# Late spectra on other array columns, 16-bit openers and unused matmuls in the recurrence of an eight-core kernel

## The chip, the cores and the metric

The kernel runs on the 8 cores of one Trainium2 chip, two dies of four cores. Every core runs the same program on its own 4 of 32 samples, with no exchange in the phase of this change. The metric is the device time in microseconds of the slowest core, as the median of the runs.

## The reference, cut to what matters

Six layers run one after the other on x of shape (32, 32, 32, 64), 1024 tokens of 64 channels a sample. The change is in the fourth, a recurrence over the tokens; beside it the kernel prepares filters for the sixth, a causal convolution by spectra.

```python
def _L2_ffn_ref(x, W, V, gamma, beta):            # x: (32, 1024, 64)
    Wx = jnp.einsum('bti,hi->bth', x, W)
    ...                                            # batch norm over all tokens
    def step(yt, wx_t):
        yt = jax.nn.sigmoid(wx_t + yt @ V.T)
        return (yt, yt)
    _, ys = jax.lax.scan(step, y0, jnp.swapaxes(Wx, 0, 1))
...
def _stu_conv(phi, u, n):                          # sixth layer
    Vf = jnp.fft.rfft(phi, n=n, axis=0)
    Uf_p = jnp.fft.rfft(u, n=n, axis=1)
    U_plus = jnp.fft.irfft(Vf[None, :, :, None] * Uf_p[:, :, None, :], n=n, axis=1)[:, :sl]
```

## The kernel before, in words

The phase is `recurrence_phase`. The 1024 tokens of a sample are cut into 64 chunks of 16 steps, and all chunks of 4 samples advance together, as if each started from a guess; a second sweep of the same 16 steps starts each chunk from the end of the one before, and a test compares the two (a serial path, not taken here, stands behind it). So there are 32 steps, n = 0 to 31. A step has two groups g of 128 columns (4 samples, 32 chunks). TensorE adds V y to a bank of accumulators (L1738: 64 rows, 64 columns, 128 moving columns, 32-bit), ScalarE takes tanh of it (L1781), and this y is the moving operand of the group's next step. A bank holds four steps (a "quad") of a group. VectorE puts the normalised Wx into it ahead of time (`fill`, L1830), so that the matmul accumulates onto it; for that the bank has to have been written once by TensorE (`opened`, L1674: an identity with Wx as the moving operand, 512 columns of 32 bits, whose values are overwritten by the fill). Each 32-bit matmul shows as two records of load and matmul.

Ahead of the steps, small matmuls (L1680 to L1683) give the sums for the normalisation, and the squares (L1689) follow the first two openers in TensorE's queue; VectorE and one GpSimd instruction turn them into scale and shift, then the fills start.

In the gaps of the steps TensorE prepares the sixth layer. Spectra of 8 blocks i: for each half of the frequencies one or two matmuls of 128 rows, 64 columns, 128 moving columns (L1698, L1699), half 0 into the output's partitions 0 to 63 and half 1 into 64 to 127, and a single top frequency (L1703, L1704) with half 0. Blocks 0 to 2 are made before step 0, blocks 3 to 7 in steps 0 to 9, a half a step, after both groups' z. ScalarE or VectorE copies them out (`take_spectra`, L1645 and L1646). From step 10 on the top-frequency filters (`top_frequency`, L1708: 64 rows, 64 columns, 8 moving columns) are made, 2 or 3 a step of 64 in all, and the rest after step 31. Then comes a matmul that counts the verdict (L1754), the block's end, and the causal attention phase, whose first matmuls are L2078 and L2069.

Everything is ordered by hand: each engine runs its list in order and waits on semaphores (`z0`, `z1`, `y0`, `y1`, `filled`, `spectrum`, `early_taken`, `late_taken`).

Of the kernel before, what the change touches and what calls it, by code (L numbers as in the profile page):

```python
# [12 lines left out]
F32 = mybir.dt.float32  # L13
BF16 = mybir.dt.bfloat16
# [7 lines left out]
OWN = ALL // CORES  # L22
SIDE = 32
T = SIDE * SIDE
C = 64
P = 128
# [16 lines left out]
NF = 128  # L43
# [1527 lines left out]
def recurrence_phase(nc, d, wx, gram, states, w, causal, gauss):  # L1571
# [14 lines left out]
    QUADS = 2 * STEPS // QUAD  # L1586
    SEQ = 512 // OWN
    TOLERANCE = 2.0 ** -20
    BATCHES = ((0, 3), (3, 6), (6, NBLK))
    EARLY = BATCHES[0][1]  # L1590
    PITCH = 144
    with ExitStack() as ctx:
        sems = ctx.enter_context(Semaphores(nc))

        def sb(name, shape, dt=F32):
            return ctx.enter_context(nc.sbuf_tensor("r_" + name, shape, dt))

        def sem(name):
            return sems.new(f"r_{name}")


        z = [[ctx.enter_context(nc.psum_tensor(f"r_z{g}{k}", [C, OWN, GCH, QUAD], F32)) for k in range(2)] for g in range(GROUPS)]
        small = ctx.enter_context(nc.psum_tensor("r_small", [P, 512], F32))
        spare = [ctx.enter_context(nc.psum_tensor(f"r_spare{k}", [P, 512], F32)) for k in range(2)]
        tops = ctx.enter_context(nc.psum_tensor("r_tops", [C, C, NBLK], F32))
# [5 lines left out]
        minus_half = sb("minus_half", [P, 1])  # L1611

        y = [[sb(f"y{w}{g}", [C, STEPS, OWN, GCH]) for g in range(GROUPS)] for w in range(2)]
        y_start = sb("y_start", [C, OWN, GCH])
        ends = sb("ends", [C, OWN, CHUNKS + 1])
        gap = sb("gap", [C, GROUPS, OWN, GCH])
# [3 lines left out]

        dve_chain = sem("dve_chain")
        S = {n: sem(n) for n in """half ones row_sum moments product squares v_scaled var rstd scaled start opened0 opened1 filled0 filled1 z0 z1 y0 y1
            judged counted verdict act_states z_seq y_seq seq_copied spectrum early_taken late_taken top cleared""".split()}
# [4 lines left out]
        def place(i):  # L1628

            nth = [i < hi for _, hi in BATCHES].index(True)  # L1630
            return (*spare, small)[nth], (i - BATCHES[nth][0]) * PITCH

        def ended(g):
            return ends[:, :, 1 + g * GCH:1 + (g + 1) * GCH]
# [6 lines left out]
        def take_spectra(copy, nth):  # L1641

            lo, hi = BATCHES[nth]
            bank = (*spare, small)[nth][:, 0:(hi - lo) * PITCH].rearrange("p (i f) -> p i f", f=PITCH)
            copy(w.psi_top[:, lo:hi].unsqueeze(2), bank[0:ROWS_F, :, NF:NF + 1])  # L1645
            return copy(w.psi[:, :, lo:hi, :], bank[:, :, 0:NF].rearrange("p i (f r) -> p r i f", r=2))  # L1646

        @block.sync
        def _(sp):
# [6 lines left out]
        @block.gpsimd  # L1656
        def _(pool):
            pool.memset(ones.ap(), 1.0).then_inc(S["ones"], 1)
            pool.memset(minus_half.ap(), -0.5).then_inc(S["half"], 1)
            pool.wait_ge(S["half"], 1)  # L1660

            pool.memset(y_start.ap(), -1.0).then_inc(S["start"], 1)
            pool.memset(ends[:, :, 0:1], -1.0).then_inc(S["start"], 1)
            pool.wait_ge(S["var"], 1)
            pool.tensor_tensor(st[:, 8:9], st[:, 7:8], minus_half.ap(), ALU.pow).then_inc(S["rstd"], 1)
            for n, (place, value) in enumerate(causal.fills):
                pool.memset(place, value).then_inc(S["cleared"], 1)
                pool.wait_ge(S["cleared"], n + 1)

        @block.tensor  # L1670
        def _(pe):
            def opened(g, k):

                pe.matmul(z[g][k].ap().rearrange("p b c s -> p (b c s)"), ident[:, 0:C], wx[:, 0, 0:512], start=True, stop=True)\  # L1674
                    .then_inc(S[f"opened{k}"], 1)

            pe.wait_ge(S["ones"], 1)
# [4 lines left out]
            for half in range(2):  # L1682
                t = pe.matmul(small[half * C:(half + 1) * C, 2:3], w_t.ap(), gram[:, C:C + 1], start=True, stop=True)  # L1683
            t.then_inc(S["moments"], 1)
            for g in range(GROUPS):
                opened(g, 0)
            pe.wait_ge(S["product"], 1)
# [4 lines left out]
            def spectrum(i, half):  # L1692

                bank, at = place(i)
                cols = slice(half * NF, (half + 1) * NF)
                rows = slice(half * ROWS_F, (half + 1) * ROWS_F)
                if i:
                    pe.matmul(bank[rows, at:at + NF], w.phis[:, i - 1, :], w.basis[:, 0, cols], start=True, stop=False)  # L1698
                t = pe.matmul(bank[rows, at:at + NF], w.phis[:, i, :], w.basis[:, 1, cols], start=(i == 0), stop=True)  # L1699
                if half == 0:  # L1700
                    at = bank[0:ROWS_F, at + NF:at + NF + 1]
                    if i:
                        pe.matmul(at, w.phis[:, i - 1, :], w.basis[:, 0, 2 * NF:], start=True, stop=False)  # L1703
                    t = pe.matmul(at, w.phis[:, i, :], w.basis[:, 1, 2 * NF:], start=(i == 0), stop=True)  # L1704
                t.then_inc(S["spectrum"], 1)
# [6 lines left out]
            for g in range(GROUPS):  # L1712
                opened(g, 1)
            for i in range(EARLY):
                for half in range(2):
                    spectrum(i, half)
            pe.wait_ge(S["v_scaled"], 1)
            pe.wait_ge(S["start"], 2)

            FIRST_TOP = 10  # L1720
            tops_made = 0
            for sweep in range(2):
                for s in range(STEPS):
                    n = sweep * STEPS + s
                    for g in range(GROUPS):
                        if s % QUAD == 0:
                            pe.wait_ge(S[f"filled{g}"], 2 * (n // QUAD) + 2)
                        if s:

                            pe.wait_ge(S[f"y{g}"], n)  # L1730
                            prev = y[sweep][g][:, s - 1]
                        elif sweep:

                            pe.wait_ge(S[f"y{g}"], n)
                            prev = ends[:, :, g * GCH:(g + 1) * GCH]
                        else:
                            prev = y_start.ap()
                        pe.matmul(z[g][n // QUAD % 2][:, :, :, s % QUAD], v_t[0:C, 0:C], prev, start=False, stop=False,  # L1738
                                  skip_group_check=True).then_inc(S[f"z{g}"], 1)
                    if n < 2 * (NBLK - EARLY):  # L1740
# [31 lines left out]

        @block.scalar
        def _(act):
            act.wait_ge(S["spectrum"], 2 * EARLY)
            take_spectra(act.copy, 0).then_inc(S["early_taken"], 1)
# [10 lines left out]
            act.copy(w.filt_top.ap(), tops.ap().rearrange("p e i -> p i e"))  # L1787
            act.wait_ge(S["verdict"], 1)
            with act.If(act.value_load(apart[0:1, 0:1]) > 0):
                for t in range(T):  # L1790
                    k, s = t // SEQ % 2, t % SEQ
                    act.wait_ge(S["z_seq"], t + 1)
                    if s == 0 and t >= 2 * SEQ:
                        act.wait_ge(S["seq_copied"], t // SEQ - 1)
                    act.activation(y_seq[k][:, s], z_seq[k][:, :, s], ACT.Tanh).then_inc(S["y_seq"], 1)
            act.nop()

        @block.vector
        def _(dve):
# [33 lines left out]
            def take_late(nth):  # L1833
                dve.wait_ge(S["spectrum"], 2 * BATCHES[nth][1])
                take_spectra(dve.tensor_copy, nth).then_inc(S["late_taken"], 1)
# [1216 lines left out]
```

## Time and profile before

| | |
|---|---|
| median of 3 runs | 1789.06 us (1788.41 to 1792.53) |
| profiled execution | 1807.24 us |
| span of its slowest core, 4 | 1805.4 us |
| spans of the 8 cores | 1783.4 to 1805.4 us |
| recurrence on core 4, first matmul to verdict | 1322.7 to 1374.7 us |
| TensorE busy, whole span | 1669.9 us, 92% |

Times in the rows are microseconds from the core's first instruction. PE is TensorE's matmul, PEld its weight load, DVE VectorE, ACT ScalarE, POOL GpSimd, SP SyncE. A line of the timeline merges neighbouring instructions of one kind: start, time from the first's start to the last's end, engine, line, tiles, shape, count, and in brackets the idle time before it and what ended it. A matmul's record holds its way through the array as well, so the starts of successive records tell the rate. The granted clock is 1.00 at 2.4 GHz and 0.50 at 1.2 GHz.

### The profile page before, as it was taken

How to read it: one execution, taken by the hardware profiler on the slowest of the kernel's cores; microseconds unless marked ns; L12 is line 12 of the kernel's file. 1: busy time of each engine (PE TensorE's matmuls, PEld its weight loads, DVE VectorE, ACT ScalarE, POOL GpSimd, SP SyncE). 2: the span in 40 equal slices, each digit the busy share in tenths (PEclk: the TensorE clock that was granted, in tenths of full speed). 3: DMA queues.
4: the chain of work that ended last, by engine and by line, in shares of the span. 5: the costliest groups of instructions: out<-in, count | busy, mean ns of one | idle time of the engine just before them, and what ended most of it. 6: DMA issues, size and time to landing. Idle time of an engine off the chain costs nothing. (4 is left out here: it accounts for less than half of the span.)

```text
span 1805.4 us, 43952 instructions; the slowest of 8 cores (1783.4 to 1805.4 us)
## 1 busy us (share of the span) xinstructions
PE 1669.9 (92%) x19058; PEld 963.2 (53%) x19058; DVE 1084.7 (60%) x2370; ACT 1058.0 (59%) x1469; POOL 486.7 (27%) x392
## 2 busy tenths in 40 slices
PE   4999999999999849999999999999977788997998
PEld 2666666666666623443343333333357334546996
DVE  4666767777777544666666666665443676723332
ACT  2444555555555419778888888888823245572332
POOL 0033344334433532333323333333240000010000
PEclk8788999999999969999999999999975678996999
DMA  7322333433340010110111110000010622100001
GB/s 197 85 63 63 83 69 71 105 69 69 66 104 25 19 29 20 44 42 24 42 36 36 53 36 24 19 13 12 1 31 4 110 50 46 22 2 2 4 4 30
DMA packets 76973, 82.31 MB, mean 46 GB/s; under 512 B 54748, under 2 KB 57436, under 8 KB 75740
## 3 DMA queue, kind: packets, MB, share of 16 engines
q1 hardware_dynamic: 76776, 79.44, 18.8%
q8 instruction: 153, 2.51, 0.6%
q14 instruction: 44, 0.36, 0.1%
HBM read 65.69 MB, written 13.73 MB: 44 GB/s over the span
## 5 line engine op out<-in xcount | busy, mean ns | idle before, releaser
L1294 ACT ACTIVATE b_e<-b_scores,b_k 128x1024 f32<-128x1024 f32 x256 | 270.8, 1108 | 91.6 <-PE b_scores L1218 90.4
L1218 PE MATMUL b_scores<-b_qa,b_ka 64*128 64x512 f32 x1024 | 255.9, 618 | 2.3 <-DVE b_k L1375 2.3
L1303 ACT ACTIVATE b_e<-b_e 128x2048 f32<-128x2048 f32 x128 | 244.9, 1913 | 8.7 <-issue 1.1
L1225 PE MATMUL b_attn<-b_e,b_xn 128*64 128x512 f32 x1024 | 247.9, 605 | 1.5 <-ACT b_e L1303 1.5
L1225 PEld LDWEIGHTS b_attn<-b_e,b_xn 128*64 128x64 f32 x1024 | 62.1, 136 | 172.0 <-issue 127.1
L1218 PEld LDWEIGHTS b_scores<-b_qa,b_ka 64*128 64x128 f32 x1024 | 88.6, 187 | 110.1 <-issue 100.9
L1094 POOL TENSOR_TENSOR b_st<-b_st,b_minus_half 128x8 f32<-128x8 f32 x64 | 105.0, 1641 | 154.4 <-DVE b_st L1344 154.4
L1089 POOL TENSOR_TENSOR b_sqr<-b_cen 128x512 f32<-128x512 f32 x64 | 66.5, 1039 | 275.2 <-DVE b_cen L1338 275.2
L2454 DVE TENSOR_REDUCE c_top<-c_rows 128x1 f32<-128x512 f32 (+3 forms) x192 | 102.1, 555 | 50.7 <-PE c_rows L2117 31.9
L2352 ACT ACTIVATE shared<-c_keys 128x512 f32<-128x512 f32 (+3 forms) x192 | 89.7, 491 | 68.6 <-PE c_keys L2136 43.2
L263 POOL TENSOR_TENSOR a_st<-a_st,a_minus_half 128x2 f32<-128x2 f32 x32 | 22.5, 703 | 330.4 <-DVE a_st L777 249.2
L326 PE MATMUL a_ps<-a_image,a_mixed_w 128*64 128x512 f32 x384 | 96.9, 638 | 4.9 <-DVE a_mixed_w L736 4.8
L2114 PE MATMUL c_rows<-c_ks,c_qs 96*128 96x512 bf16 (+3 forms) x192 | 74.5, 393 | 10.7 <-DVE c_top L2454 5.7
L595 ACT COPY a_ft<-a_ps 64x512 f32<-64x512 f32 x64 | 37.0, 578 | 74.9 <-PE a_ps L404 74.1
L606 ACT ACTIVATE a_big<-a_ps,a_b 128x512 f32<-128x512 f32 x64 | 44.0, 688 | 58.6 <-PE a_ps L435 58.6
L1351 DVE TENSOR_TENSOR b_xn<-b_cen,b_st 128x512 f32<-128x512 f32 (+1 forms) x64 | 66.9, 1045 | 16.2 <-POOL b_st L1094 16.2
L2031 POOL TENSOR_TENSOR c_st<-c_st,c_minus_half 128x8 f32<-128x8 f32 x8 | 13.1, 1638 | 233.6 <-DVE c_st L2420 233.6
L2133 PE MATMUL c_keys<-c_qs,c_ks 99*128 99x512 bf16 (+3 forms) x192 | 63.9, 342 | 9.1 <-DMA c_ks<-bounce_scratch 5.3
L2710 ACT COPY g_filt<-g_made 128x512 f32<-128x512 f32 x56 | 32.9, 588 | 65.9 <-PE g_made L2656 65.9
L815 DVE COPY a_ft<-a_ps 64x512 f32<-64x512 f32 x64 | 44.4, 693 | 43.7 <-PE a_ps L404 42.8
L270 POOL TENSOR_TENSOR a_ln<-a_ln,a_minus_half 128x8 f32<-128x8 f32 x30 | 49.3, 1643 | 77.1 <-DVE a_ln L835 77.1
L435 PE MATMUL a_ps<-a_xt,a_w 64*128 64x512 f32 x256 | 66.2, 634 | 3.1 <-DVE a_big L826 0.9
(384 smaller groups left out, 3550.3 us busy)
## 6 DMA issues: line engine op xcount, KB each, us to landing
a_image<-xp_dram SPq DMA_DIRECT2D x64, 289.0 KB, 8.1
a_xs<-xc_dram SPq DMA_DIRECT2D x16, 512.0 KB, 6.4
a_xr<-x_dram SPq DMA_DIRECT2D x32, 256.0 KB, 9.3
x_scratch<-a_x SPq DMA_DIRECT2D x32, 256.0 KB, 2.7
n_x2in<-x_scratch SPq DMA_DIRECT2D x32, 256.0 KB, 2.7
b_m_in<-stu_m_dram SPq DMA_DIRECT2D x16, 512.0 KB, 4.5
bounce_scratch<-c_parts SPq DMA_DIRECT2D x8, 384.0 KB, 4.2
c_qs<-bounce_scratch SPq DMA_DIRECT2D x24, 128.0 KB, 5.0
```

Of the source, the lines that this page charges most:

```text
L326: pe.matmul(ps1[yp * C:(yp + 1) * C, s, 0:512], mixed_w[:, e, s * COLUMNS + t * C:s * COLUMNS + (t + 1) * C], image[:, 2 * e + s, yp:yp + ...
L435: m = pe.matmul(ps0[:, s, half * 512:(half + 1) * 512], w0[rows, hh * P:(hh + 1) * P], xt[rows, 2 * e + s, 0:512], start=True, stop=True)
L1089: pool.tensor_tensor(sqr[k].ap(), cen[k].ap(), cen[k].ap(), ALU.mult).then_inc(S[f"sqr{k}"], 1)
L1094: pool.tensor_tensor(st[k][:, 2], st[k][:, 3], minus_half.ap(), ALU.pow).then_inc(S[f"rstd{k}"], 1)
L1218: t = pe.matmul(scores[:, kb % 2, h * HT:(h + 1) * HT], ka[rows, m % 2, kb * P:(kb + 1) * P], qa[rows, m % 2, :], start=True, stop=True)
L1225: t = pe.matmul(attn[h * C:(h + 1) * C, m % 2, :], xn[:, m % 3, token_block(kb), :], e2[:, kb % 4, h * HT:(h + 1) * HT], start=(kb == 0), ...
L1294: act.activation(e1[:, kb % 4], scores[:, kb % 2], ACT.Exp, bias=k2[:, m % 2, kb * 32:kb * 32 + 1]).then_inc(S["e1"], 1)
L1303: act.activation(e2[:, pair], e1[:, pair], ACT.Exp).then_inc(S["e2"], 2)
L1351: dve.tensor_tensor(out, cen[k][:, :, from_channel:C], per_tile(st[k][:, 2], C - from_channel), ALU.mult)\
L2114: t = pe.matmul(rows_ps[:, n % 2, 0:hi - lo], qs[0:R, slot, h, qb * P:(qb + 1) * P], ks[0:R, slot, h, lo:hi], start=True, stop=not diagonal)
L2352: act.activation(p[:, (g % 2) * H + h, 0:hi - lo], keys_ps[:, n % 2, 0:hi - lo], ACT.Exp).then_inc(S["e"], 1)
L2454: dve.tensor_reduce(top[:, lo // 512, h * KB + qb:h * KB + qb + 1], rows_ps[:, n % 2, 0:hi - lo], X, ALU.max, negate=True)\
```

## The change

Five things change, all in the recurrence phase.
1. The openers are a 16-bit matmul of zeros over all 128 partitions of the bank, from a new tile `opener` that GpSimd sets; TensorE waits for it.
2. Late spectra (blocks 3 to 7) put both halves into the output's partitions 64 to 127 of three banks, and are cut into four single matmuls; one follows the z of each group, so steps 0 to 9 have one after group 0 and one after group 1. Their top frequencies follow in steps 10, 11 and 12, one a group. The early ones do both halves, then the top.
3. VectorE's copies of the late spectra take each half from partitions 64 to 127 (two copies a batch, batches of 2, 2 and 1 blocks), and one copy takes the late tops.
4. The top-frequency filters write partitions 64 to 127, start at step 14 instead of 10, and are placed behind each group's z, two a group (one at every second step's group 0), 63 of 64 within the steps.
5. From step 10 on each step ends with `awake`, a matmul that nobody reads: 64 rows (64 to 127), 64 columns (64 to 127), 256 moving columns of 32 bits, into the unused half of a z bank.

```diff
-    BATCHES = ((0, 3), (3, 6), (6, NBLK))
-    EARLY = BATCHES[0][1]
+    EARLY = 3
...
+        z_bank = [[ctx.enter_context(nc.psum_tensor(f"r_z{g}{k}", [P, OWN, GCH, QUAD], F32)) for k in range(2)] for g in range(GROUPS)]
+        z = [[z_bank[g][k][0:C] for k in range(2)] for g in range(GROUPS)]
...
+        tops_bank = ctx.enter_context(nc.psum_tensor("r_tops", [P, C, NBLK], F32))
+        tops = tops_bank[C:P]
...
+            pool.memset(opener.ap(), 0.0).then_inc(S["opener"], 1)
...
-                pe.matmul(z[g][k].ap().rearrange("p b c s -> p (b c s)"), ident[:, 0:C], wx[:, 0, 0:512], start=True, stop=True)\
+                pe.matmul(z_bank[g][k].ap().rearrange("p b c s -> p (b c s)"), opener[:, 0:P], opener.ap(), start=True, stop=True)\
                     .then_inc(S[f"opened{k}"], 1)
...
+            def late_spectrum(i, piece):
+
+                half, k = piece // 2, piece % 2
                 cols = slice(half * NF, (half + 1) * NF)
...
+                t = pe.matmul(late_halves(i)[:, cols], w.phis[:, i - 1 + k, :], w.basis[:, k, cols], start=(k == 0), stop=(k == 1))
+                if piece == 3:
+                    t.then_inc(S["spectrum"], 1)
+
+            def late_top_frequency(i):
+                for k in range(2):
+                    t = pe.matmul(late_top(i), w.phis[:, i - 1 + k, :], w.basis[:, k, 2 * NF:], start=(k == 0), stop=(k == 1))
+                if i == NBLK - 1:
+                    t.then_inc(S["spectrum"], 1)
+
+            def awake(g, k, n):
+
+                cols = slice(0, n)
+                out = z_bank[g][k][C:P].rearrange("p b c s -> p (b c s)")[:, cols]
+                pe.matmul(out, ident[C:P, C:P], w.phis[C:P].rearrange("p n r -> p (n r)")[:, cols], start=True, stop=True,
+                          skip_group_check=True)
...
-            FIRST_TOP = 10
+            late = [(i, piece) for i in range(EARLY, NBLK) for piece in range(4)]
+            FIRST_TOP = 14
...
-                    if n < 2 * (NBLK - EARLY):
-                        spectrum(EARLY + n // 2, n % 2)
-                    if n == FIRST_TOP:
-                        pe.wait_ge(S["early_taken"], 1)
-                        pe.wait_ge(S["late_taken"], 2)
-                    if n >= FIRST_TOP:
-                        for _ in range(2 + n % 2):
-                            top_frequency(tops_made)
-                            tops_made += 1
+                        nth = n * GROUPS + g
+                        if nth < len(late):
+                            if nth == 16:
+                                pe.wait_ge(S["early_taken"], 1)
+                            late_spectrum(*late[nth])
+                        elif nth < len(late) + NBLK - EARLY:
+                            late_top_frequency(EARLY + nth - len(late))
+                        elif n >= FIRST_TOP:
+                            if n == FIRST_TOP and g == 0:
+                                pe.wait_ge(S["late_taken"], 4)
+                            for _ in range(2 if nth % 4 else 1):
+                                top_frequency(tops_made)
+                                tops_made += 1
+                    if n >= len(late) // GROUPS:
+                        awake(n % 2, n // QUAD % 2, 256)
...
+            def take_late(bank, lo, hi):
+
+                dve.wait_ge(S["spectrum"], hi if hi < NBLK else NBLK + 1)
+                source = bank[C:P, 0:(hi - lo) * 2 * NF].rearrange("p (i h f r) -> p h r i f", h=2, f=NF // 2, r=2)
+                for half in range(2):
+                    t = dve.tensor_copy(w.psi[half * C:(half + 1) * C, :, lo:hi, :], source[:, half])
+                t.then_inc(S["late_taken"], 1)
...
             fill(2)
-            take_late(1)
+            take_late(spare[1], 3, 5)
             fill(3)
-            take_late(2)
+            take_late(small, 5, 7)
+            take_late(spare[0], 7, 8)
+            take_tops()
             fill(4)
```

## Rows read from the trace of the kernel before

**Rows 1.** The page: span, and two matmul groups of other phases.
```profile
span 1805.4 us, 43952 instructions; the slowest of 8 cores (1783.4 to 1805.4 us)
...
L1225 PE MATMUL b_attn<-b_e,b_xn 128*64 128x512 f32 x1024 | 247.9, 605 | 1.5 <-ACT b_e L1303 1.5
...
L2114 PE MATMUL c_rows<-c_ks,c_qs 96*128 96x512 bf16 (+3 forms) x192 | 74.5, 393 | 10.7 <-DVE c_top L2454 5.7
```

**Rows 2.** Windows of core 3: bounds, length, busy us per engine, granted clock (PEclk), DMA.
```profile
1329.00:1331.90 2.90, 2.81 (x30) 2.49 (x30) 1.65 (x5) 1.47 (x6) 1.33 (x1) 1.00 0.00 0
1331.90:1356.20 24.30, 24.30 (x161) 24.30 (x160) 12.05 (x33) 9.62 (x36) 0.00 (x0) 0.50 0.01 1
```

**Rows 3.** Windows of core 4, by stage of the phase.
```profile
1323.60:1327.80 4.20, 4.20 (x14) 1.33 (x12) 0.30 (x2) 0.00 (x0) 0.00 (x0) 0.50 0.54 103
...
1331.50:1344.40 12.90, 12.73 (x102) 9.83 (x101) 7.68 (x15) 5.38 (x22) 12.61 (x6) 1.00 0.01 3
1344.40:1347.70 3.30, 3.21 (x37) 2.89 (x36) 2.04 (x5) 1.76 (x8) 1.33 (x1) 1.00 0.02 5
1347.70:1370.70 23.00, 23.00 (x156) 22.97 (x155) 11.64 (x33) 9.22 (x35) 0.00 (x0) 0.51 0.00 1
```

**Rows 4.** Timeline of core 4, loads and matmuls of steps 1 to 3, with spectra.
```profile
1333.80 0.19 PEld L1698 LDWEIGHTS r_spare<-shared 128*64 128x64 f32 x2 [0.17 <-issue]
...
1334.38 0.65 PE L1738 MATMUL r_z<-r_y,n_v_t 64*64 64x128 f32 x4
...
1334.96 0.19 PEld L1698 LDWEIGHTS r_spare<-shared 128*64 128x64 f32 x2 [0.17 <-issue]
...
1335.23 0.38 PE L1699 MATMUL r_spare<-shared 128*64 128x128 f32 x2
1335.45 0.22 PE L1703 MATMUL r_spare<-shared 128*64 128x1 f32 x2
...
1335.72 0.65 PE L1738 MATMUL r_z<-r_y,n_v_t 64*64 64x128 f32 x4
```

**Rows 5.** Timeline, a step with tops at the full clock.
```profile
1346.94 0.65 PE L1738 MATMUL r_z<-r_y,n_v_t 64*64 64x128 f32 x4
...
1347.33 0.47 PEld L1708 LDWEIGHTS r_tops<-w_psi_top,w_mats 64*64 64x64 f32 x6
1347.41 0.49 ACT L1781 ACTIVATE r_y<-r_z 64x128 f32<-64x128 f32 x2 [0.30 <-PE r_z L1738]
...
1347.73 0.41 PEld L1738 LDWEIGHTS r_z<-r_y,n_v_t 64*64 64x64 f32 x4
```

**Rows 6.** Timeline, a step with tops at the low clock.
```profile
1351.32 1.09 PE L1738 MATMUL r_z<-r_y,n_v_t 64*64 64x128 f32 x4
1352.20 0.75 PE L1708 MATMUL r_tops<-w_psi_top,w_mats 64*64 64x8 f32 x6
1352.81 1.09 PE L1738 MATMUL r_z<-r_y,n_v_t 64*64 64x128 f32 x4
```

**Rows 7.** Timeline, openers, squares and the first early spectrum.
```profile
1323.71 3.65 PE L1674 MATMUL r_z<-shared,n_ident 128*64 128x512 f32 x4
...
1327.30 0.38 PE L1689 MATMUL r_small<-r_ones,r_moment 64*64 64x1 f32 x4
...
1329.05 0.14 PEld L1699 LDWEIGHTS r_spare<-shared 128*64 128x64 f32 x1 [0.29 <-issue]
```

**Rows 8.** Timeline, VectorE's first fills and GpSimd's long memset.
```profile
1329.78 4.58 DVE L1830 TENSOR_SCALAR r_z<-shared,r_st 64x256 f32<-64x256 f32 x8
...
1335.40 10.34 POOL L1667 MEMSET c_ks<- 32x12288 bf16 x1
```

**Rows 9.** Timeline of the next phase: filters made in four tiles of 64x64.
```profile
1381.64 1.98 PE L2069 MATMUL c_keys<-w_psi,w_mats 64*64 64x64 f32 x64
```

**Rows 10.** Timeline, end of the phase.
```profile
1373.65 0.14 DVE L1869 TENSOR_SCALAR r_verdict<-r_verdict 64x1 f32<-64x1 f32 x1
...
1374.14 0.35 PE L1754 MATMUL r_small<-r_verdict,r_ones 64*64 64x1 f32 x2
```

More of the change, by code:

```diff
@@ L1613, in recurrence_phase @@
         y = [[sb(f"y{w}{g}", [C, STEPS, OWN, GCH]) for g in range(GROUPS)] for w in range(2)]
+        opener = sb("opener", [P, 512], BF16)
         y_start = sb("y_start", [C, OWN, GCH])
@@ L1622, in recurrence_phase @@
         S = {n: sem(n) for n in """half ones row_sum moments product squares v_scaled var rstd scaled start opened0 opened1 filled0 filled1 z0 z1 y0 y1
-            judged counted verdict act_states z_seq y_seq seq_copied spectrum early_taken late_taken top cleared""".split()}
+            judged counted verdict act_states z_seq y_seq seq_copied spectrum early_taken late_taken top cleared opener""".split()}
         next_loaded = sem("next_loaded")
@@ L1626, in recurrence_phase, with early, late_halves, late_top @@
         block = ctx.enter_context(nc.Block())
-        def place(i):
-            nth = [i < hi for _, hi in BATCHES].index(True)
-            return (*spare, small)[nth], (i - BATCHES[nth][0]) * PITCH
+        def early(i):
+            return spare[0][:, i * PITCH:(i + 1) * PITCH]
+        def late_halves(i):
+            bank, at = ((spare[1], 0), (spare[1], 2 * NF), (small, 0), (small, 2 * NF), (spare[0], 0))[i - EARLY]
+            return bank[C:P, at:at + 2 * NF]
+        def late_top(i):
+            return spare[0][C:P, 2 * NF + i:2 * NF + i + 1]
+        def take_early(copy):
+            bank = spare[0][:, 0:EARLY * PITCH].rearrange("p (i f) -> p i f", f=PITCH)
+            copy(w.psi_top[:, 0:EARLY].unsqueeze(2), bank[0:ROWS_F, :, NF:NF + 1])
+            return copy(w.psi[:, :, 0:EARLY, :], bank[:, :, 0:NF].rearrange("p i (f r) -> p r i f", r=2))
         def ended(g):
@@ L1639, in into @@
             return out[:, first:last, g * GCH:(g + 1) * GCH], y[1][g][:, first:last, half * HALF + j]
[L1641 to L1646, printed above, removed]
         @block.sync
@@ L1684, in _ @@
             t.then_inc(S["moments"], 1)
+            pe.wait_ge(S["opener"], 1)
             for g in range(GROUPS):
@@ L1690, in _, with early_spectrum @@
             t.then_inc(S["squares"], 1)
-            def spectrum(i, half):
-                bank, at = place(i)
-                cols = slice(half * NF, (half + 1) * NF)
[L1696 to L1705, printed above, removed]
+            def early_spectrum(i):
+                at = early(i)
+                for half in range(2):
+                    cols = slice(half * NF, (half + 1) * NF)
+                    rows = slice(half * ROWS_F, (half + 1) * ROWS_F)
+                    if i:
+                        pe.matmul(at[rows, 0:NF], w.phis[:, i - 1, :], w.basis[:, 0, cols], start=True, stop=False)
+                    pe.matmul(at[rows, 0:NF], w.phis[:, i, :], w.basis[:, 1, cols], start=(i == 0), stop=True)
+                at = at[0:ROWS_F, NF:NF + 1]
+                if i:
+                    pe.matmul(at, w.phis[:, i - 1, :], w.basis[:, 0, 2 * NF:], start=True, stop=False)
+                pe.matmul(at, w.phis[:, i, :], w.basis[:, 1, 2 * NF:], start=(i == 0), stop=True).then_inc(S["spectrum"], 1)
@@ L1714, in _ @@
             for i in range(EARLY):
-                for half in range(2):
-                    spectrum(i, half)
+                early_spectrum(i)
             pe.wait_ge(S["v_scaled"], 1)
             pe.wait_ge(S["start"], 2)
-            FIRST_TOP = 10
+            late = [(i, piece) for i in range(EARLY, NBLK) for piece in range(4)]
+            FIRST_TOP = 14
             tops_made = 0
@@ L1774, in _ @@
         def _(act):
-            act.wait_ge(S["spectrum"], 2 * EARLY)
-            take_spectra(act.copy, 0).then_inc(S["early_taken"], 1)
+            act.wait_ge(S["spectrum"], EARLY)
+            take_early(act.copy).then_inc(S["early_taken"], 1)
             for n in range(2 * STEPS):
@@ L1786, in _ @@
             act.wait_ge(S["top"], 1)
-            act.copy(w.filt_top.ap(), tops.ap().rearrange("p e i -> p i e"))
+            act.copy(w.filt_top.ap(), tops.rearrange("p e i -> p i e"))
             act.wait_ge(S["verdict"], 1)
@@ L1831, in fill, with take_tops @@
                             .then_inc(S[f"filled{g}"], 1)
-            def take_late(nth):
-                dve.wait_ge(S["spectrum"], 2 * BATCHES[nth][1])
-                take_spectra(dve.tensor_copy, nth).then_inc(S["late_taken"], 1)
+            def take_late(bank, lo, hi):
+                dve.wait_ge(S["spectrum"], hi if hi < NBLK else NBLK + 1)
+                source = bank[C:P, 0:(hi - lo) * 2 * NF].rearrange("p (i h f r) -> p h r i f", h=2, f=NF // 2, r=2)
+                for half in range(2):
+                    t = dve.tensor_copy(w.psi[half * C:(half + 1) * C, :, lo:hi, :], source[:, half])
+                t.then_inc(S["late_taken"], 1)
+            def take_tops():
+                dve.wait_ge(S["spectrum"], NBLK + 1)
+                dve.tensor_copy(w.psi_top[:, EARLY:], spare[0][C:P, 2 * NF + EARLY:2 * NF + NBLK]).then_inc(S["late_taken"], 1)
             fill(0)
```

2 lines of the change are left out of this document (removed).

## The prediction

> **What bounds the kernel now.** The page comes first [rows 1]: the profiled execution took 1807.24 us around its slowest core's span of 1805.4; the median of the runs is 1789.06. The change touches only the recurrence, some 50 us, so the question is what bounds that phase. Core 4 is the profiled one. I make the sum on it and put it on the median, since the other cores run the phase in the same way (core 3's windows [rows 2]).
>
> The windows by stage [rows 3] cut the phase: the opening to 1331.5, ten steps with late spectra (12.9 us), four steps n=10 to 13 with tops at the full clock (3.3 us), then the starts of n=14 to 31 in 23.0 us at a granted clock of 0.51, and the end. TensorE is busy all through, so either its queue or the chain z, tanh, z sets the time. The timelines say which. A step with spectra has 4 z records (each 32-bit matmul is two), then 4 spectrum records, in even steps 4 short ones too. Two long records take 0.22 us (1335.23 to 1335.45), 0.108 each. From z (1334.38) to the spectrum's load (1334.96) it is 0.58 us, and 0.58 back from the one at 1333.80 [rows 4]: 0.43 of work and 0.15 of switching each way, 1.16 in all, 1.34 with the short ones. With tops at the full clock a step is 0.79 [rows 5]: z to tanh 0.47, tanh 0.27, semaphores 0.05; the chain binds, and the 1.16 above it are TensorE's queue. At the low clock four z records take 0.88 with an exposed load (0.213 each), six tops 0.61 (about 0.107) [rows 6]: 1.49, and 1.28 with four; TensorE binds, mean 1.39.
>
> **Opening.** The squares stand behind four records of 0.85 us (3.65 us) [rows 7]. A 16-bit matmul of 512 columns has one record, and it is about 0.2 us shorter than a 32-bit one (393 ns against 605, of other phases) [rows 1]; that is the difference of a stream of 0.43 and one of 0.21 at the full clock, so 0.43 at the low one. Two take 0.9, the squares with two switches 0.4, two more openers 0.9: the early spectra start at about 1325.9 instead of 1329.05. They took 2.4 us, at the full clock; with fewer long records ahead of them I expect the low one for most of them: 20 records x 0.213 and the short ones, 4.6, the first z at 1330.5 instead of 1331.5. Were the clock up midway, 1329.4. VectorE's chain (2.1 us from the squares' end at 1327.68 to the fill at 1329.78, now from 1325.3) and the first fill (two of the eight, 1.1) end at 1328.6 [rows 8]; they hide. So -1.0, bounds -2.1 and 0. GpSimd's new memset costs 0.43 us (10.34 us for 12288 16-bit columns [rows 8]), after the first small one at 1322.7; TensorE asks for it at 1323.6, so it hides; uncovered it would cost its 0.43.
>
> **Late spectra, n=0 to 9.** The same matmuls, but a piece after each z instead of all after both. z stays a 64x64 tile, a piece is 128x64: four switches a step instead of two. A group is 0.215 + 0.15 + 0.215 + 0.15 = 0.73, ten steps 14.5, against 12.9: +1.6 (bounds below). That the pieces go to columns 64 to 127 doesn't help: in the kernel before, every odd step's half already lies there, and its switch (1333.80) shows the same 0.17 us of "issue" as the even one's (1334.96) [rows 4]. The Trainium skill (TensorEngine Tiling, Key Properties) has tiles execute in parallel, but a change of tiling mode drain the engine; by the first alone a step would be the chain's 0.79, by the second 1.46. The trace is with the second.
>
> **n=10 to 13.** A late top: z 0.215, switch 0.15, four short records 0.20, back 0.12, 0.68 a group; two in n=10 and n=11, one in n=12. The unused 256-column matmul has records twice as long as z's, 0.213 at the full clock; the second can run beside the next z, on other rows and columns: 0.26 a step with its load, 0.47 if not. That 64x64 tiles run beside each other is shown by the next phase: 64 records of 64 columns in 1.98 us at the low clock, where one alone would stream 0.107 [rows 9]. At the full clock the four steps are 1.6 + 1.6 + 1.1 + 0.8 = 5.1 against 3.3.
>
> **Does the clock hold?** It fell on core 3 after 2.9 us of top steps, on core 4 after more than 3.3, on both after the spectrum steps had kept it [rows 2, 3]. TensorE was busy throughout. What it did just before was 4 z records of 0.107, all on 64 rows, per 0.79 us, and short tops. In the new n=10 and n=11 it does 4 x 0.107 + 2 x 0.213 = 0.85 us of 64-row records per 1.6 us: no more per microsecond than in the steps that lost the clock, for 3.2 us, after spectrum steps that are thinner than before too (0.86 in 1.45 against 0.86 in 1.25). So I expect the fall within n=10 to 12, some steps earlier than before. Then nothing restores it: before, 0.50 stayed to the end with TensorE 24.30 of 24.30 us busy [rows 2]. n=10 to 13 are then 1.6 + 2.1 + 1.9 + 1.3 = 6.9 (half of n=11 at the full clock): +3.6, bounds +1.8 and +6.3.
>
> **Tops, n=14 on.** 3.5 a step instead of 2.5. At the low clock: z 0.85, tops 7 x 0.107 = 0.75, less up to 0.4 where a first top load runs beside z's last record (now other columns), plus 0.43 of the unused matmul: 1.63; 1.45 if every load overlaps; with no overlap 1.60 + 0.85 = 2.45. I take 1.55, with the overlap of [rows 9]: 17 x 1.55 = 26.4 against 23.0, +3.4 (bounds +1.7 and +18.7).
>
> **End.** One top is left over instead of nine; the counting matmul, asked for at 1373.79, came at 1374.14 [rows 10]: -0.3. VectorE's copies (two a late batch instead of one, and one for the tops) lie between fills; TensorE's wait for them at n=14 has n=13 and the group's z as cover, uncovered it would cost one copy, about half a fill's 0.57. The fill for n=16 stands behind the same copies and has two steps. SyncE's queue is untouched, GpSimd's longer by the memset.
>
> **Sum.** -1.0 + 1.6 + 3.6 + 3.4 - 0.3 = +7.3 us: 1814.5 for the profiled execution, 1796.4 on the median. I say 1796.
>
> **Rivals.** *The unused matmuls hold the clock* (the change does as it says, and wins). For it: from n=13 on long records fill nearly the whole step, and the thin stretch is only 3.2 us, when core 4 kept its clock through 3.3 us of thin steps. Then n=10 to 13 cost +1.8. A step from n=14 is z 0.43 + tops 7 x 0.06 (six loads in 0.47 less one's 0.13 [rows 5]) - 0.2 beside z + 0.26 = 0.90, above the chain's 0.79: 15.3, -7.7; the end -0.7. Sum -1.0 + 1.6 + 1.8 - 7.7 - 0.7 = -6.0: 1783. It decides when the granted clock is 1.00 at n=14 on the slowest core. Chance 0.25. The Trainium skill (TensorE: Matmul & The Clock Gate, HAM oscillation) lays the fall on idle gaps between matmuls; by that rule the clock would hold here, 1783. The trace doesn't agree with the rule: the clock fell after TensorE was busy 2.81 of 2.90 us [rows 2].
>
> *A core never gets its clock up.* Before, it was 0.50 to 1327.8, under the openers' almost unbroken 128-row records, and 1.00 at 1331.5 [rows 3]. Now these are 0.9 us, a gap, 0.9 and 4.6 of spectra, and then z steps. A core that misses the rise runs at the low clock throughout: a group 0.43 + 0.13 + 0.43 + 0.13 (openers end near 1327.17, squares start at 1327.30 [rows 7]) and 0.2 of exposed loads, a step 2.66, ten 26.6 (+13.7); n=10 to 13 9.6 (+6.3); then +3.4, opening -0.8: +22.6, 1811. One core of eight is enough; against it, the early spectra are as dense as the openers. 0.14.
>
> *Pieces run beside z*: steps of 0.79 (-5.0), the clock holds, n=10 to 13 as before, then -7.7, end and opening -1.7: -14.4, 1775. The switch of [rows 4] speaks against it. 0.05. *Nothing overlaps at the low clock*: +22.6, 1811, [rows 9] against. 0.03. The likeliest, the clock lost by n=12, has 0.50 and its own range of 1791 to 1801. The rest, 0.03, lies in between.
>
> **Numbers.** About 0.3% (5.4 us) is what can be told from no change: 1783.7 to 1794.4. Faster: most of the first rival and the third, 0.23. Same: the rest of the first, a third of the likeliest (steps of 1.45, an opening gain of 2), 0.24. Slower 0.53. The range reaches from 1780 to 1812, with some 0.15 outside.
>
> **What would show it.** Right: squares some 1.2 us after the first opener instead of 3.6; z to z 1.44 to 1.46 in n=0 to 9, with 0.17 of issue four times a step; a granted clock of 0.50 from about n=11; steps of 1.45 to 1.65 after. Wrong: a clock of 1.00 at n=14 and steps under 1.0; no issue gap between z and the pieces; z steps of 2.6. What would make the prediction wrong above all is the clock in n=10 to 12, on which 13 us hang.

## The result and the profile after

The changed kernel takes 1797.05 us (median of 13 runs) against 1789.82 us: ratio 1.0032, 95% interval 1.0022 to 1.0042, so 4 to 7.5 us slower. Runs with a die at a lower clock throughout are left out of every ratio.

The profiled executions can't be compared whole: on core 4 the first opener starts at 1302.03 us now and at 1323.71 before [rows 7], and nothing ahead of it was changed. So I count from the first opener. To the matmul that counts the verdicts it is 50.43 us on core 4 before [rows 7, 10] and 55.97 us now (1302.03 to 1358.00, last row of the second fence below), +5.5; over the cores 50.1 to 50.7 before and 54.8 to 56.0 now. I call this the phase's length. From there to the end it is 431.3 and 433.2 us on core 4, and over the cores 426.8 to 434.7 before and 427.7 to 434.6 now, so no difference shows there. The loss lies in the phase.

The page of the changed kernel:
```profile
span 1791.9 us, 44035 instructions; the slowest of 8 cores (1787.3 to 1791.9 us)
...
L1225 PE MATMUL b_attn<-b_e,b_xn 128*64 128x512 f32 x1024 | 247.9, 605 | 1.5 <-ACT b_e L1303 1.5
```
The large matmul group of [rows 1] is as it was. Timeline of core 4, opening and first steps (start, length):
```profile
1302.03 1.04 PE L1682 MATMUL r_z<-r_opener 128*128 128x512 bf16 x2
1302.99 0.38 PE L1698 MATMUL r_small<-r_ones,r_moment 64*64 64x1 f32 x4
1303.31 1.03 PE L1682 MATMUL r_z<-r_opener 128*128 128x512 bf16 x2
1304.27 0.70 PE L1709 MATMUL r_spare<-shared 128*64 128x128 f32 x4
...
1304.93 0.69 PE L1708 MATMUL r_spare<-shared 128*64 128x128 f32 x4
1305.39 0.66 PE L1709 MATMUL r_spare<-shared 128*64 128x128 f32 x4
...
1307.56 0.68 PE L1767 MATMUL r_z<-r_y_start,n_v_t 64*64 64x128 f32 x2
1308.17 0.69 PE L1719 MATMUL r_spare<-shared 128*64 128x128 f32 x2
1308.79 0.69 PE L1767 MATMUL r_z<-r_y_start,n_v_t 64*64 64x128 f32 x2
...
1357.99 0.27 PE L1789 MATMUL r_small<-r_verdict,r_ones 64*64 64x1 f32 x2 [1.80 <-DVE r_verdict L1914]
```
The squares come 0.96 us after the first opener (3.6 before), and the first z at 5.53 (7.80). Then a group of z and piece takes 1.23 us, a step 2.46, where I had 1.46. The windows by stage, as [rows 3] (bounds, length, busy us by engine, granted clock), say why:
```profile
1302.03:1307.56 5.53, 5.53 (x40) 3.83 (x39) 3.51 (x14) 0.00 (x0) 3.34 (x4) 0.50 0.76 208
1307.56:1332.23 24.67, 24.67 (x82) 11.47 (x81) 8.41 (x17) 5.94 (x22) 13.58 (x6) 0.50 0.05 8
1332.23:1340.20 7.97, 7.97 (x44) 4.94 (x44) 1.29 (x4) 1.89 (x7) 0.00 (x0) 0.50 0.00 0
1340.20:1345.10 4.90, 4.90 (x63) 3.87 (x59) 4.25 (x10) 2.44 (x9) 0.00 (x0) 0.50 0.01 3
1345.10:1355.12 10.02, 10.02 (x166) 7.22 (x164) 7.55 (x21) 6.74 (x25) 0.00 (x0) 1.00 0.01 2
```
The clock did not rise in the opening on any of the eight cores. The ten spectra steps ran at half the clock (24.7 us instead of 12.9), and n=10 to 13 too (8.0 instead of 3.3). Under the unused matmuls it then came back, 39.4 to 43.1 us after the first opener, and stayed through the last step. A step before and one after that rise:
```profile
1340.80 0.18 PEld L1767 LDWEIGHTS r_z<-r_y,n_v_t 64*64 64x64 f32 x1 [0.31 <-ACT r_y L1816]
...
1340.81 0.27 PE L1737 MATMUL r_tops<-w_psi_top,w_mats 64*64 64x8 f32 x1
...
1340.82 0.69 PE L1733 MATMUL r_z<-shared,n_ident 64*64 64x256 f32 x1
...
1341.85 0.18 PEld L1767 LDWEIGHTS r_z<-r_y,n_v_t 64*64 64x64 f32 x1
...
1350.40 0.32 PE L1767 MATMUL r_z<-r_y,n_v_t 64*64 64x128 f32 x1
...
1350.76 0.43 PE L1733 MATMUL r_z<-shared,n_ident 64*64 64x256 f32 x1
...
1351.19 0.32 PE L1767 MATMUL r_z<-r_y,n_v_t 64*64 64x128 f32 x1
```
1.05 us a step at the low clock and 0.79 at the full one, z to z: z, tops and the unused matmul start within 0.02 us of each other and run beside each other, and only the chain z, tanh, z is left. Before, [rows 6] show 1.49 with six top records on z's own tile.

### The profile page after: what moved, and what is told of

Read it like the earlier page. It is cut to its first block and busy times, and to the rows that moved or that the text cites. A ratio compares the mean times of both kernels' runs of the same rounds, so it can differ in the third digit from the quotient of the medians.

```text
span 1791.9 us, 44035 instructions; the slowest of 8 cores (1787.3 to 1791.9 us)
## 1 busy us (share of the span) xinstructions
PE 1654.0 (92%) x19098; PEld 939.1 (52%) x19098; DVE 1082.4 (60%) x2373; ACT 1057.7 (59%) x1469; POOL 487.1 (27%) x393
## 5 line engine op out<-in xcount | busy, mean ns | idle before, releaser
L326 PE MATMUL a_ps<-a_image,a_mixed_w 128*64 128x512 f32 x384 | 91.0, 609 | 4.8 <-DVE a_mixed_w L736 4.8
L815 DVE COPY a_ft<-a_ps 64x512 f32<-64x512 f32 x64 | 44.4, 694 | 41.1 <-PE a_ps L404 40.2
L1367 DVE COPY b_ka<-b_work 128x1024 f32<-128x1024 f32 x32 | 39.2, 1224 | 49.7 <-PE b_work L1168 49.7
```

What stands on the lines that cost most here:

```text
L326: pe.matmul(ps1[yp * C:(yp + 1) * C, s, 0:512], mixed_w[:, e, s * COLUMNS + t * C:s * COLUMNS + (t + 1) * C], image[:, 2 * e + s, yp:yp + ...
```

## The experiments

The ratios of these runs have intervals of 0.5 to 1.4% to either side, and the most that any of them gains in the phase, 12 us, is 0.7%. So the mechanism is read from the granted clock and the phase's length in each trace. A trace is one execution; where the clock does the same on all its cores, they agree to 1.2 us. In the diffs below, the tile `opener`, its memset and TensorE's wait for it come or go with the 16-bit openers, and the 128-partition z banks and `awake` itself come with the unused matmuls.

**Openers in 32 bits again.** Theory: the short openers cost the clock's rise. Rival: the late pieces' order does.
```diff
-pe.matmul(z_bank[g][k].ap().rearrange("p b c s -> p (b c s)"), opener[:, 0:P], opener.ap(), start=True, stop=True)
+pe.matmul(z[g][k].rearrange("p b c s -> p (b c s)"), ident[:, 0:C], wx[:, 0, 0:512], start=True, stop=True)
```


> The changed kernel with one part undone: the openers are the 32-bit identity with Wx again, the rest of the change stays. Theory (the long openers are what let TensorE's clock rise in the opening, and the 16-bit ones cost that rise): first z some 7.8 us after the first opener instead of 5.5, granted clock 1.00 there, steps of 1.44 to 1.47 us in n=0 to 9 instead of 2.46, n=10 to 13 in 5 to 7 us instead of 8.0, and the clock at 1.00 at the end of the phase; +2.3 for the opening, -10 for the spectra steps, -1 to -3 after: 1785 to 1788 against 1797 of the change. Rival (the clock stays low because the spectra are now one piece after each z, whatever opens the banks): first z at 7.8, steps 2.46 as before, 1799.


Core 4, n=0 to 9, then three stretches of the later steps:
```profile
1308.82:1323.32 14.50, 14.43 (x82) 7.57 (x80) 9.00 (x18) 5.76 (x22) 14.21 (x6) 1.00 0.00 1
1323.32:1325.90 2.58, 2.58 (x24) 1.68 (x22) 0.00 (x0) 0.90 (x4) 0.00 (x0) 1.00 0.00 0
1325.90:1332.80 6.90, 6.90 (x61) 4.84 (x62) 4.37 (x12) 2.71 (x10) 0.00 (x0) 0.51 0.01 2
1332.80:1344.00 11.20, 9.85 (x185) 7.48 (x183) 8.71 (x24) 7.53 (x28) 0.00 (x0) 1.00 0.01 1
```
The clock rose on all cores, and ten steps took 14.5 us: four switches of 0.15 at the full clock, as I had sized them. In n=11 or 12 the clock fell on all cores (24.6 to 26.2 us after the first opener), as I had forecast; 6.8 us later it was back. Phase 45.7 to 46.0 us, 4.5 us under before and 10 under the change. The ratio to before, 0.9941 (0.9891 to 0.999), agrees with that within its interval.

**16-bit openers as long as the 32-bit ones.** Is it the zeros or the length?
```diff
+for _ in range(3):
+    pe.matmul(z_bank[g][k].ap().rearrange("p b c s -> p (b c s)"), opener[:, 0:P], opener.ap(), start=True, stop=True)
 pe.matmul(z_bank[g][k].ap().rearrange("p b c s -> p (b c s)"), opener[:, 0:P], opener.ap(), start=True, stop=True)
```


> The changed kernel, every 16-bit opener issued four times, so that the openers stream as long as the 32-bit ones did (4 x 0.43 = 1.7 us each at the low clock). Theory (the length of dense work counts, not its type or its zeros): the same as with 32-bit openers, clock 1.00 at the first z, steps 1.44 to 1.47, 1785 to 1788. Rival (zeros or 16 bits count less for the clock): clock 0.50 and steps of 2.46 as in the change, first z at some 7.8, 1799.


The clock rose on all eight, 2.5 to 5.6 us after the first opener; phase 45.3 to 46.2 us, as with 32 bits. The ratio, 0.998 (0.9908 to 1.0051), decides nothing. So zeros were no hindrance to the rise, and this run still has the new tile's memset and wait: of what the openers' change brought, their shorter time is what matters.

**16-bit openers alone, in the kernel before** (64 columns, as its bank has).
```diff
-pe.matmul(z[g][k].ap().rearrange("p b c s -> p (b c s)"), ident[:, 0:C], wx[:, 0, 0:512], start=True, stop=True)
+pe.matmul(z[g][k].ap().rearrange("p b c s -> p (b c s)"), opener[:, 0:C], opener.ap(), start=True, stop=True)
```


> The kernel before with one part of the change alone: the openers are 16-bit zeros (64 output columns, as the bank has there), spectra and tops where they were. Theory (short openers cost the rise): granted clock 0.50 from the opening through n=9, first z at some 5.5 us, a step with spectra 2.1 to 2.3 us instead of 1.29 (four z records 0.85, four spectrum records 0.85, the short ones, two switches of 0.19), ten steps 22, n=10 to 13 in 5.6 instead of 3.3, the rest at the low clock as before: -2.3 + 9 + 2.3 = +9, about 1799. Rival (the order of the spectra costs the rise): the clock comes up as before, only the opening is shorter, 1787 to 1788.


Core 4, opening and n=0 to 9:
```profile
1302.81:1308.70 5.89, 5.89 (x42) 4.35 (x40) 3.84 (x15) 0.00 (x0) 3.70 (x4) 0.51 0.82 205
1308.70:1321.12 12.42, 12.42 (x101) 9.82 (x100) 6.99 (x14) 5.27 (x22) 12.13 (x6) 1.00 0.08 14
```
My theory fell: with short openers the clock rose on all eight cores all the same (4.1 to 5.8 us after the first opener), ahead of any late spectrum. The phase was 47.9 to 48.6 us, a gain of 2.2 (ratio 0.9969, 0.9885 to 1.0053). So the loss needs the short openers and one thing more, and that lies before the first z. Two differences are left there: 128-column openers, whose tile isn't the spectra's, and the early spectra's order.

**Those two, one by one and together, in the changed kernel.** The width alone:
```diff
-pe.matmul(z_bank[g][k].ap().rearrange("p b c s -> p (b c s)"), opener[:, 0:P], opener.ap(), start=True, stop=True)
+pe.matmul(z[g][k].rearrange("p b c s -> p (b c s)"), opener[:, 0:C], opener.ap(), start=True, stop=True)
```


> The changed kernel with its 16-bit openers 64 output columns wide (into the accumulator's 64 rows alone) instead of 128, nothing else. With 16-bit openers alone in the kernel before the clock rose 4.1 to 5.8 us after the first opener, in the change it did not; ahead of that moment the two differ in the openers' width and in the order of the early spectra. Theory (the width: 64-column openers have the tile shape of the spectra, so no drain stands between them, and TensorE is just busy enough): the clock rises within 6 us of the first opener, first z at 5 to 6, steps of 1.45 in n=0 to 9, n=31 at 41 to 43 us instead of 53, 1785 to 1787. Rival (the early spectra's new order runs two halves beside each other and is thinner): the clock stays at 0.50 until n=16 to 18 as in the change, 1797.


The order (with the narrow openers, and with the wide ones):
```diff
 for half in range(2):
...
+    if half == 0:
+        top = at[0:ROWS_F, NF:NF + 1]
+        if i:
+            pe.matmul(top, w.phis[:, i - 1, :], w.basis[:, 0, 2 * NF:], start=True, stop=False)
+        pe.matmul(top, w.phis[:, i, :], w.basis[:, 1, 2 * NF:], start=(i == 0), stop=True)
-at = at[0:ROWS_F, NF:NF + 1]
-if i:
-    pe.matmul(at, w.phis[:, i - 1, :], w.basis[:, 0, 2 * NF:], start=True, stop=False)
-pe.matmul(at, w.phis[:, i, :], w.basis[:, 1, 2 * NF:], start=(i == 0), stop=True).then_inc(S["spectrum"], 1)
```


> The changed kernel with 64-column 16-bit openers and, in the early spectra, the order of the kernel before (first half, its top frequency, second half) instead of both halves and then the top. With the openers' width alone undone one core of eight got its clock up. Theory (openers' width and the early spectra's order together are what the clock lacks): it rises on all eight cores 4.0 to 5.9 us after the first opener, as with 16-bit openers in the kernel before, n=31 at 40 to 43 us instead of 53. Rival (something else of the change, after the early spectra, costs the rise): at most one or two cores rise, the others stay at 0.50 until n=16 to 18.

> The changed kernel with the early spectra in the order of the kernel before, its openers still 128 columns wide. Theory (both count, the drain after 128-column openers and the order): the clock rises on some cores at most, between none as in the change and all as with both undone. Rival (the order alone decides): it rises on all eight within 6 us of the first opener, n=31 at 40 to 43 us.


With the width alone, by which I had expected all eight, one core's clock rose, core 2's. Its n=0 to 9, and core 0's:
```profile
1307.72:1322.10 14.38, 14.38 (x82) 7.57 (x80) 8.88 (x18) 5.78 (x22) 14.09 (x6) 1.00 0.15 30
```
```profile
1336.07:1360.80 24.73, 24.73 (x82) 11.52 (x82) 8.59 (x17) 5.93 (x22) 13.75 (x6) 0.50 0.06 14
```
Core 2 had a phase of 43.2 us, the others 55.0 to 55.5 (ratio 1.017, 1.0031 to 1.031). With the order alone seven of eight rose (43.5 to 44.4 us; core 7 not, 56.1), with both all eight (41.2 to 44.0). Core 4's n=0 to 9, with the order alone and then with both:
```profile
1311.63:1326.00 14.37, 14.37 (x81) 7.57 (x80) 8.06 (x16) 5.76 (x22) 13.21 (x6) 1.00 0.12 23
```
```profile
1329.71:1344.10 14.39, 14.39 (x81) 7.58 (x80) 8.06 (x16) 5.79 (x22) 13.21 (x6) 1.00 0.06 10
```
These two kernels ran too seldom for a ratio. The order decides most; my expectation for the order alone was too low. That the width does the rest hangs on one core in one execution. Chance alone hardly makes the change's eight cores miss: the kernel without unused matmuls below has the same opening, and there too all eight stayed low. Core 7 of the kernel with the order alone, at the low clock, shows what the order does, beside the changed kernel's timeline above:
```profile
1325.30 1.04 PE L1682 MATMUL r_z<-r_opener 128*128 128x512 bf16 x2
...
1327.54 0.70 PE L1709 MATMUL r_spare<-shared 128*64 128x128 f32 x4
...
1328.20 0.67 PE L1708 MATMUL r_spare<-shared 128*64 128x128 f32 x2
1328.66 0.63 PE L1709 MATMUL r_spare<-shared 128*64 128x128 f32 x2
...
1331.41 0.69 PE L1769 MATMUL r_z<-r_y_start,n_v_t 64*64 64x128 f32 x2
```
The old order needs 3.87 us for the early spectra, the change's 3.29: both halves, one after the other in the queue and on different columns, run beside each other (four records start to start in 0.46 us, 1304.93 to 1305.39, where the old order has two in 0.46, 1328.20 to 1328.66). So the same matmuls end 0.6 us sooner, and the z steps with their switches begin that much earlier. With the short openers, this order costs the rise and with it some 12 us of the phase (54.8 to 56.0 in the change, 43.5 to 44.4 on seven cores with the old order). Whether it does so by the 0.6 us or by how the records lie on the array, no run separates.

**Without the unused matmuls**, in the changed kernel.
```diff
-  if n >= len(late) // GROUPS:
-      awake(n % 2, n // QUAD % 2, 256)
```


> The changed kernel without its unused matmuls, nothing else. Theory (they are what brings the clock back): granted clock 0.50 from the opening to the end of the phase; steps from n=14 of 1.05 to 1.1 us throughout instead of 0.79 to 0.85 after n=17, so some 19 instead of 15 us for n=14 to 31, and 0.5 at the end: about +4, 1801. Rival (the tops, now beside z on other columns, bring it back by themselves): the clock rises at the same place, 1797.


Core 4, n=10 to 13 and n=14 to 31:
```profile
1332.00:1339.10 7.10, 7.10 (x38) 4.90 (x38) 1.29 (x4) 1.90 (x7) 0.00 (x0) 0.50 0.00 0
1339.10:1357.30 18.20, 18.20 (x191) 14.63 (x191) 12.57 (x34) 9.22 (x34) 0.00 (x0) 0.50 0.01 2
```
0.50 to the end on all cores, phase 58.2 to 58.7 us: the unused matmuls gain 2.7 on core 4, though in n=10 to 13 they cost 0.9 (8.0 against 7.1), and without them the clock does not come back (ratio 1.0006, 0.992 to 1.0092, too wide to tell).

**Unused matmuls alone, in the kernel before**, from n=10.
```diff
 for _ in range(2 + n % 2):
     top_frequency(tops_made)
     tops_made += 1
+awake(n % 2, n // QUAD % 2, 256)
```


> The kernel before (32-bit openers, spectra and tops where they were) with one part alone: the unused matmul of 256 columns at the end of every step from n=10. Theory (it holds the clock by itself once the spectra steps have had it up): granted clock 1.00 from n=0 to the end of the phase, no step longer than 0.80 to 0.90, n=14 to 31 in 14.5 to 15.5 us instead of 22.9 to 23.2, so n=31 at some 39.5 to 40 us after the first opener instead of 47.5: -8, 1781 to 1782. Rival (one unused matmul a step beside tops on z's own columns is not enough, the clock needs the tops beside z too): it falls at n=11 to 14, steps from there 1.39 to 1.6, 1790 to 1794.


Core 4, n=14 to 31, against the last of [rows 3]:
```profile
1331.36:1345.10 13.74, 13.74 (x191) 12.81 (x189) 10.91 (x30) 8.22 (x35) 0.00 (x0) 1.00 0.00 1
```
The clock holds on all cores, steps of 0.81; phase 40.5 to 40.9 us, -9.6 by this one line. The whole kernel doesn't show it: it has no ratio, and its two times that can be compared, 1802.05 and 1803.97 us, lie within those of the kernel before beside them (1789.23 to 1814.65).

**Two switches instead of four** (32-bit openers, so that the clock is up).
```diff
-  late_spectrum(*late[nth])
+  if g:
+      late_spectrum(*late[nth - 1])
+      late_spectrum(*late[nth])
```


> The changed kernel with the 32-bit openers (so that the clock is up in n=0 to 9), and both spectrum pieces of a step after the second z instead of one after each: two changes of tile shape a step instead of four, the same matmuls. Theory (each change costs 0.15 us at the full clock, and other columns save nothing): steps of 1.16 instead of 1.45, ten in 11.6 instead of 14.4, -2.9 against the same kernel with one piece after each z. Rival (the pieces run partly beside z, and the four changes cost nothing): steps stay at 1.45, because the stream of z and pieces sets them.


One group of the kernel with four switches, one step of this one, both core 4:
```profile
1312.57 0.43 PE L1764 MATMUL r_z<-r_y,n_v_t 64*64 64x128 f32 x2
1312.93 0.19 PEld L1716 LDWEIGHTS r_spare<-shared 128*64 128x64 f32 x2 [0.17 <-issue]
...
1313.29 0.43 PE L1764 MATMUL r_z<-r_y,n_v_t 64*64 64x128 f32 x2
```
```profile
1314.23 0.65 PE L1764 MATMUL r_z<-r_y,n_v_t 64*64 64x128 f32 x4
...
1314.81 0.41 PEld L1716 LDWEIGHTS r_spare<-shared 128*64 128x64 f32 x4 [0.17 <-issue]
...
1315.39 0.41 PEld L1764 LDWEIGHTS r_z<-r_y,n_v_t 64*64 64x64 f32 x4 [0.17 <-issue]
```
1.44 us a step with four, 1.16 with two: 0.14 each. The kernel before has 1.16 with two as well [rows 4], and 1.34 with four short records more where the half lies on z's own columns, so other columns save nothing. Phase 41.4 to 43.4 us (ratio 0.9954, 0.9907 to 1.0). On three cores the clock didn't fall in n=10 to 12 at all; those are the phases of 41.4.

**The parts that pay, together.** The diff against the kernel before:
```diff
-pe.matmul(z[g][k].ap().rearrange("p b c s -> p (b c s)"), ident[:, 0:C], wx[:, 0, 0:512], start=True, stop=True)
+pe.matmul(z[g][k].rearrange("p b c s -> p (b c s)"), opener[:, 0:C], opener.ap(), start=True, stop=True)
...
+tops = tops_bank[C:P]
...
 for g in range(GROUPS):
...
+    if n >= FIRST_TOP:
+        for _ in range(min(1 + g, C - tops_made)):
+            top_frequency(tops_made)
+            tops_made += 1
...
-    for _ in range(2 + n % 2):
-        top_frequency(tops_made)
-        tops_made += 1
+if n >= FIRST_TOP:
+    awake(n % 2, n // QUAD % 2, 256)
```


> The parts that paid, together, on the kernel before: 16-bit openers of 64 columns, the spectra where they were (one half after both z of a step), tops on columns 64 to 127 after each group's z from n=10 (three a step), the unused matmul from n=10. Theory: the clock rises before the first z (at 5.1 to 5.9 us) and stays up; ten spectra steps in 12.4 to 12.9, then 22 steps of 0.79 to 0.80: n=31 at 35 to 36.5 us after the first opener instead of 47.5, -11 to -12, about 1778. Rival (the rise or the hold is lost when the parts meet): a stretch at 0.50, n=31 at 40 or more, 1783 or more.


Core 4, n=0 to 9, then n=14 to 31:
```profile
1308.18:1320.58 12.40, 12.40 (x101) 9.82 (x100) 7.04 (x14) 5.29 (x22) 12.11 (x6) 1.00 0.09 15
...
1324.10:1337.80 13.70, 13.20 (x210) 8.83 (x205) 10.94 (x30) 9.26 (x35) 0.00 (x0) 1.00 0.01 2
```
Phase 38.1 to 38.5 us on all cores, 12.0 under before and 17 under the change. The ratio to before, 0.9939 (0.9888 to 0.999), agrees: some 1779 us, between 1770 and 1788. So it beats the kernel before, if by a margin the interval leaves wide, and with it the change.

**How much unused work it takes.** The combined kernel with none, and with 128 columns.
```diff
-  awake(n % 2, n // QUAD % 2, 256)
+  awake(n % 2, n // QUAD % 2, 128)
```


> The combined kernel (16-bit openers of 64 columns, spectra as before, tops on columns 64 to 127 beside z from n=10) without the unused matmuls. Theory (they hold the clock, the tops don't): up to n=10 as with them (18.5 to 18.8 us after the first opener), then the granted clock falls to 0.50 by n=14 and stays; steps of 1.05 to 1.1, set by the chain, n=31 at 40 to 42 us instead of 35.7 to 36.0. Rival (tops beside z keep TensorE dense enough): clock 1.00 throughout, n=31 at 36.

> The combined kernel with unused matmuls of 128 columns instead of 256. Theory (what counts is how much TensorE streams per step): half as much is between none, which lets the clock fall, and 256, which holds it; by the steps with 256 columns (z 0.43 of stream, unused 0.43, of 0.80) and the thin ones that lost the clock (z 0.43 of 0.79 and short tops) I expect it to fall still, later or on some cores only, n=31 at 37 to 41 us. Rival (any second matmul a step, beside z, is enough): the clock holds on all cores, n=31 at 35.7 to 36.0, 1778 to 1780.


None (core 4, n=14 on); then 128 columns, core 2 and core 4:
```profile
1323.30:1342.00 18.70, 18.70 (x180) 13.43 (x180) 11.82 (x33) 9.36 (x35) 0.00 (x0) 0.50 0.01 2
```
```profile
1343.40:1362.00 18.60, 18.59 (x216) 13.28 (x216) 11.86 (x33) 9.38 (x36) 0.00 (x0) 0.51 0.01 2
...
1341.20:1358.40 17.20, 13.94 (x256) 9.73 (x256) 13.10 (x35) 10.33 (x41) 1.14 (x1) 1.00 0.01 2
```
Without, the clock fell on all cores (phase 42.6 to 43.0; one run, no ratio); with 128 columns seven cores held it (38.4 to 38.5) and one lost it (42.8). A kernel ends with its slowest core, so half the work isn't safely enough: ratio 0.9947 (0.9883 to 1.0011).

## Why the prediction was right, and where it was wrong

The time came out right, 1796 for 1797, but by luck, as most of its terms were wrong: a large loss that I had given to one rival and a gain that I had given to another cancel. Two signs that I had named for being wrong both came: z steps near 2.6 (2.46), and steps under 1.0 in the tops. Core 4, from the fences above:

| step | predicted | measured |
|---|---|---|
| opening | -1.0 | -2.3 |
| n=0 to 9 | +1.6 | +11.8 |
| n=10 to 13 | +3.6 | +4.7 |
| n=14 to 31 | +3.4 | -8.1 |
| end | -0.3 | -0.6 |
| sum | +7.3 | +5.5 |

- *Opening.* The openers and squares came as worked out. The early spectra I put at 4.6 us, one record after another; they took 3.3, since the new order runs the halves beside each other. The price of that is the next step.
- *Late spectra.* This is the step that failed: I had the clock up in n=0 to 9. The rival "a core never gets its clock up" (0.14) had it right, with 26.6 us for 24.7, and on all eight cores rather than on one; its total, 1811, was too high, since it too left the clock low to the end. I had held against it that the early spectra are as dense as the openers, but had not seen that in the new order they are over sooner, in 3.29 us instead of 3.87 at the low clock. The sizing itself was right: at the full clock the steps took 14.5 us, as said, and other columns save none of a switch's 0.14.
- *n=10 to 13.* "The clock falls within n=10 to 12" couldn't be seen in the change, where it was down already; with the 32-bit openers it did so on all cores. The price here, +4.7, is near the forecast's +3.6 though the path differs: here the clock was down from the start of the phase.
- *Tops.* Two claims failed. Nothing restores the clock, I wrote, from a stretch that had no unused matmuls; the unused matmuls did, and without them it stayed down. And a step at the low clock is 1.05 us, not 1.55: on different tiles z, tops and unused matmul overlap wholly, loads too, as the 64x64 tiles of [rows 9] do; I had counted on a part of that only. At the full clock it is 0.79, where the rival *the unused matmuls hold the clock* had 0.90.
- *The clock's rule.* By the Trainium skill (TensorE: Matmul & The Clock Gate, HAM oscillation) the clock is lost in idle gaps. The traces here don't agree: with the 32-bit openers it fell right after TensorE had been busy 2.58 of 2.58 us. Nor does a busy TensorE raise it: it stayed at 0.50 with 24.67 of 24.67 us busy, and was kept at 1.00 with 13.94 of 17.20.

What stays open, beside how the order acts: in four of these kernels one core alone went the other way on the same instructions. With the width alone core 2 rose, with the order alone core 7 did not; with both, core 5 kept its clock after n=10; with 128 unused columns, core 2 lost it. In the last two the odd core is the one whose clock had risen early, 4.2 and 4.3 us after the first opener where the others have 5.5 to 5.8, and with two switches the three cores that kept it had risen at 4.2 to 4.5. So when the rise falls against the steps seems to matter; no run varies that alone.

## What to carry to other kernels

At a low clock, ask what TensorE streams, not whether it is busy: small matmuls with switches between them read as 100% busy and don't raise it. A saving just ahead of a clock-bound stretch can cost far more than it gives: the new order of the early spectra saves 0.6 us and, with the short openers, loses 12. So look at the granted clock of every core after each such edit. An unused matmul on the array's idle rows and columns, of the same tile shape, costs a chain-bound step next to nothing (0.81 against 0.79 us) and by itself took 9.6 us from the phase here; where TensorE's queue binds, it costs (0.9 us in n=10 to 13).

## What the runs showed of the hardware

- A matmul whose tile shape differs from the one before (64x64 and 128x64) costs 0.14 us at the full clock and about 0.19 at the low one (groups of 1.23 us with 0.85 of stream), on whatever columns; tiles of one shape on other rows or columns overlap wholly.
- With 256-column unused matmuls in every step, a granted clock that had fallen rose again: after 6.8 us on all cores of the kernel with 32-bit openers, after 3.4 to 10.3 us on cores of the others. Begun ahead of the fall, in the kernel before, they held it on all eight cores. In the combined kernel, matmuls of half the columns held it on seven of eight.
- The clock rose under openers of 16-bit zeros as under those of 32-bit data, where they streamed as long (four short openers in the place of each), 2.5 to 5.6 us and 4.1 to 5.7 us after the first opener.
